# Eight semaphores in place of four for two weight matrices, and one for each of five small loads, in a transformer layer on eight cores

## The chip, the cores and the metric

The kernel runs on the 8 cores of one Trainium2 chip. Each core works by itself on two of the sixteen sequences. The metric is the device time of the slowest core, in microseconds (us).

## The reference

One layer: x is 16 sequences of 2048 tokens of width 2048.

```python
x = x + attn(layernorm(x), Wq, Wk, Wv, Wo)     # 16 heads, causal, ALiBi bias
x = x + ffn(layernorm(x), W, b, lora_A, lora_B, gate_w, gate_b)

def ffn(x, W, b, A, B, gate_w, gate_b):
    base = x @ W.T + b
    topk_logits, topk_idx = top_k(x @ gate_w.T + gate_b, 2)   # of 8 experts
    gates = softmax(topk_logits)
    xA = einsum('nd,erd->ner', x, A)                          # rank 16
    delta_all = einsum('ner,eor->neo', xA, B)
    return base + sum(take(delta_all, topk_idx) * gates)
```

The second residual branch is thus one 2048 x 2048 product and a LoRA update with a gate over 8 experts.

## The kernel before

`_build_seq` plans one sequence, and runs twice (s = 0 and 1). It has three blocks, each of which ends in a barrier of all engines.

Block A: layer norm, the transposes, and attention for 16 heads. The change does not touch it.

Block B (from the line `woT = ...` on) is the output projection. Wo is held whole in SBUF as bf16, and is loaded by 16 DMAs (L378) on GpSimd's queue, one for each chunk c of 128 input channels; each reads 1 MB of float32 and writes 512 KB of bf16. TensorE takes the 16 tiles of 128 tokens one after the other. For a tile it runs over the chunks c and, within a chunk, over four output groups og of 512 columns: 64 matmuls of 128 x 512 (L402) into four PSUM banks. Ahead of the matmul with og = 0 of the chunks 0, 4, 8 and 12 stands a wait on one of four semaphores s_wg, for all four DMAs of a group of four chunks. VectorE adds x (L413), GpSimd stores the tile to DRAM (L423). After the last store GpSimd waits for the two store semaphores and the four s_wg, and the barrier of L450 follows.

Block C is the feed-forward part. GpSimd first issues five small loads (L500): la (the LoRA matrix A, tile at), lb (B, tile bt), gw (the gate's weights), fb (the bias b) and gb (the gate's bias). All five count on one semaphore, s_dl. Then come the 16 DMAs of Wf (L506), grouped by four on s_wg as in block B. `_plan_ffn` plans the 16 token tiles. What TensorE does for a tile, in its order:

- 16 transposes (L897, tile ptc), which VectorE copies to cT (L903)
- the gate: 16 matmuls of 8 columns (L919, tile cpg) and one for the bias (L926). Each of the 16 waits for its quarter of cT, and the first also for the last reader of the PSUM tile and for s_dl
- x A: 16 matmuls of 128 columns (L940, tile cpx)
- `base_chunks(0)` and `base_chunks(1)`: 16 matmuls of 512 columns (L1054, tile cb) for each output group; those of group 0 wait at dc = 0, 4, 8, 12 for s_wg
- the spread of the gates (L1067, L1075), which waits for a chain of 22 small VectorE operations and one exponential
- `finish_og`: the bias row (L1093) and the LoRA product (L1099), then VectorE adds the residual (L1106)
- the same for the groups 2 and 3.

A wait is an instruction of its own in the engine's stream:

```python
def th(e, f=f, wl=wl, inc=inc, amt=amt):
    for (h, v) in wl:
        e.wait_ge(h, v)
    ins = f(e)
```

Nothing leaves out a wait that an earlier one has already made good, so every tile repeats those on s_wg and s_dl. Before any of this TensorE has nothing to do: its first matmul of block B needs Wo, and block C's needs the small loads.

## Time and profile before

| | us |
|---|---|
| median of the two timed runs | 4648.61 (4648.17 to 4649.06) |
| the profiled execution | 4654.17 |
| its span on the slowest core (core 1), first to last instruction | 4652.5 |
| spans of the eight cores | 4615.9 to 4652.5 |
| TensorE busy in the span | 3854.2 (83%) |
| TensorE idle before L402, for wo | 84.9 |
| TensorE idle before L1054, for wf | 66.8 |
| TensorE idle before L919, for gb | 53.3 |

The page shows the core that took longest. Durations of the sections below are from that one execution. A line of the timeline gives start, duration, engine, line, operation, out<-in and a count, and in brackets how long the engine had been idle and what ended that. A matmul's duration is from its start to its modelled end and overlaps the next one, so the distance of two starts tells the pace.

### The profile page before, as it was taken

Reading aid. Unit: us, or ns where it says so; the run is one execution under the profiler, and the core shown is the slowest. Engines: PE = TensorE matmul, PEld = TensorE weight load, DVE = VectorE, ACT = ScalarE, POOL = GpSimd, SP = SyncE. Lnnn points to the kernel's source line nnn. Section 1 sums busy time; section 2 is a strip of 40 time slices with the busy share of each in tenths; the row PEclk is TensorE's granted clock in tenths of the full one; section 3 lists DMA queues with packets and bytes.
Section 4 is the critical chain, followed back from the end, with each engine's and each line's share of the span. In section 5 each row is a group of like instructions: output and inputs, shape, how many; then the busy total and the mean of one; then the engine's idle time right before and its main releaser. Section 6 shows DMA issues by size and latency. Waiting matters only on the chain. (4 is left out here: it accounts for less than half of the span.)

```text
span 4652.5 us, 72317 instructions; the slowest of 8 cores (4615.9 to 4652.5 us)
## 1 busy us (share of the span) xinstructions
PE 3854.2 (83%) x18452; PEld 1817.7 (39%) x18452; DVE 1664.1 (36%) x4528; ACT 1140.7 (25%) x2606; POOL 543.4 (12%) x1106
## 2 busy tenths in 40 slices
PE   2889889989998696688828898899899986957888
PEld 1334444434443243344413344444344442423444
DVE  1334454445445111233313344543544451112333
ACT  5233342233223100011152333422332231000111
POOL 3111010011000101011131110100110001010110
PEclk9877877877787797788857778778878877977888
DMA  4111100110010646312141111001101106562121
GB/s 152 28 23 19 24 15 15 24 19 15 16 22 6 136 154 137 81 74 82 64 160 27 24 19 24 15 15 24 19 15 19 24 1 149 159 133 75 73 73 73
DMA packets 55564, 258.82 MB, mean 56 GB/s; under 512 B 13720, under 2 KB 13984, under 8 KB 34720
## 3 DMA queue, kind: packets, MB, share of 16 engines
q0 software_dynamic: 36464, 119.66, 13.1%
q1 hardware_dynamic: 14128, 100.98, 6.6%
q10 hardware_dynamic: 4608, 33.56, 2.1%
q8 instruction: 201, 3.29, 0.3%
q14 instruction: 163, 1.34, 0.1%
HBM read 273.15 MB, written 67.11 MB: 73 GB/s over the span
## 5 line engine op out<-in xcount | busy, mean ns | idle before, releaser
L803 ACT ACTIVATE prT<-dg,cstt 128x128 bf16<-128x128 f32 (+1 forms) x576 | 216.8, 387 | 1964.7 <-POOL dg L775 1660.9
L764 DVE TENSOR_SCALAR sp<-ps 128x512 f32<-128x512 f32 (+3 forms) x1104 | 628.3, 594 | 101.2 <-ACT prT L817 21.8
L755 PE MATMUL ps<-QT,KT 128*128 128x512 bf16 (+3 forms) x1104 | 492.1, 477 | 142.1 <-DVE sp L764 60.3
L698 PE MATMUL pz<-va,prT 128*128 128x129 bf16 x3652 | 552.9, 265 | 53.8 <-ACT prT L803 29.3
L1054 PE MATMUL cb<-wf,cT 128*128 128x512 bf16 x2048 | 518.2, 417 | 81.3 <-DMA wf<-wf 66.8
L828 ACT ACTIVATE prT<-sp,cstt 128x128 bf16<-128x128 f32 (+2 forms) x1368 | 578.1, 487 | 0.5 <-DVE sp L764 0.4
L402 PE MATMUL bp<-wo,zTt 128*128 128x512 bf16 x2048 | 457.9, 388 | 84.9 <-DMA wo<-wo 84.9
L611 PE MATMUL pp<-xnT,wv 128*128 128x512 bf16 x2048 | 495.4, 407 | 0.1
L698 PEld LDWEIGHTS pz<-va,prT 128*128 128x128 bf16 x3652 | 375.1, 103 | 276.8 <-issue 192.7
L611 PE MATMUL pp<-xnT,wq 128*128 128x512 bf16 x2048 | 447.3, 379 | 0.0
L611 PE MATMUL pp<-xnT,wk 128*128 128x512 bf16 x2048 | 447.2, 379 | 0.0
L775 POOL TENSOR_TENSOR dg<-sp,cstt 128x128 f32<-128x128 f32 x512 | 232.0, 453 | 1160.3 <-DVE sp L764 849.4
L1054 PEld LDWEIGHTS cb<-wf,cT 128*128 128x128 bf16 x2048 | 215.0, 105 | 368.5 <-issue 179.9
L402 PEld LDWEIGHTS bp<-wo,zTt 128*128 128x128 bf16 x2048 | 203.3, 100 | 338.9 <-issue 107.6
L611 PEld LDWEIGHTS pp<-xnT,wv 128*128 128x128 bf16 x2048 | 209.7, 103 | 275.1 <-issue 65.7
L611 PEld LDWEIGHTS pp<-xnT,wk 128*128 128x128 bf16 x2048 | 200.5, 98 | 241.5
L611 PEld LDWEIGHTS pp<-xnT,wq 128*128 128x128 bf16 x2048 | 200.3, 98 | 241.7
L755 PEld LDWEIGHTS ps<-QT,KT 128*128 128x128 bf16 x1104 | 112.6, 102 | 412.8 <-issue 409.6
L413 DVE TENSOR_TENSOR b<-bp,bx 128x512 f32<-128x512 f32 x128 | 79.5, 683 | 466.9 <-PE bp L402 466.9
L621 DVE CAST vT<-pp 128x512 bf16<-128x512 f32 x128 | 88.5, 691 | 408.5 <-PE pp L611 408.5
L320 PE MATMUL ptp<-idbt,prT 128*128 128x128 bf16 x512 | 74.8, 300 | 192.6 <-POOL prT L574 127.3
L628 DVE TENSOR_SCALAR QT<-pp 128x512 bf16<-128x512 f32 x128 | 88.5, 692 | 353.6 <-PE pp L611 353.6
(105 smaller groups left out, 2409.7 us busy)
## 6 DMA issues: line engine op xcount, KB each, us to landing
prT<-x SPq DMA_DIRECT2D x32, 1024.0 KB, 5.0
bx<-x SPq DMA_DIRECT2D x32, 1024.0 KB, 6.6
x2d<-b POOLq DMA_DIRECT2D x32, 1024.0 KB, 8.6
c<-x2d ACTq DMA_DIRECT2D x32, 1024.0 KB, 4.9
out<-co SPq DMA_DIRECT2D x32, 1024.0 KB, 4.1
wv<-wv POOLq DMA_DIRECT2D x32, 512.0 KB, 5.2
wq<-wq POOLq DMA_DIRECT2D x32, 512.0 KB, 5.2
wk<-wk POOLq DMA_DIRECT2D x32, 512.0 KB, 5.1
```

Of the source, the lines that this page charges most:

```text
L402: lambda e, i=i, b=b, c=c, og=og: e.matmul(po[4 * b + og][:, :], zT[:, c * SEQL + i * 128: c * SEQL + (i + 1) * 128], woT[:, c * D + og * 512:
L413: lambda e, b=b, og=og: e.tensor_tensor(x2b[b][:, og * 512:(og + 1) * 512], po[4 * b + og][:, :], xb[b][:, og * 512:(og + 1) * 512], ALU.add),
L611: lambda e, dc=dc, tg=tg, bk=bk, w_sb=w_sb: e.matmul(ppb[bk][:, :], w_sb[:, dc * DH:(dc + 1) * DH], xnT[:, dc * SEQL + tg * 512: dc * SEQL ...
L621: lambda e, tg=tg, bk=bk, dst=dst: e.tensor_copy(dst[:, tg * 512:(tg + 1) * 512], ppb[bk][:, :]),
L628: e.tensor_scalar(dst[:, tg * 512:(tg + 1) * 512], ppb[bk][:, :], scale, None, ALU.mult),
L698: lambda e, ps_=ps_, c=c, c0=c0, qt=qt: e.matmul(pz[qt % 2][:, 0:129], probsT[:, ps_: ps_ + 128], vaug[:, c * VSLOT: c * VSLOT + 129], sta ...
L755: lambda e, c=c, q0=q0, n=n, bank=bank: e.matmul(psc[bank][:, 0:n], KT[:, c * 128:(c + 1) * 128], QT[:, q0 * 128: q0 * 128 + n], start=Tru ...
L764: lambda e, n=n, bank=bank, buf=buf: e.tensor_scalar(spanb[buf][:, 0:n], psc[bank][:, 0:n], 1024.0, -1024.0, ALU.min, ALU.max),
L775: lambda e, buf=buf: e.tensor_tensor(diagb[:, :], spanb[buf][:, 0:128], cst[:, CST_CAUSALT:CST_CAUSALT + 128], ALU.add),
L803: soff=soff: e.activation(probsT[:, pslot:pslot + min(ncols, 128)], diagb[:, soff:soff + min(ncols, 128)] if ncols == 64 else diagb[:, 0:128],
L828: buf=buf, bcol=bcol: e.activation(probsT[:, pslot: pslot + ncols], spanb[buf][:, soff: soff + ncols], AF.Exp, bias=cst[:, bcol:bcol + 1]),
L1054: lambda e, bi=bi, dc=dc, og=og, bk=bk: e.matmul(b["pb"][bk][:, :], b["xnT2"][bi][:, dc * 128:(dc + 1) * 128], b["wfT"][:, dc * D + og * 5 ...
```

## The change

The 16 chunks of Wo and of Wf are waited for in eight groups of two, in place of four groups of four. The five small loads get a semaphore each, and another order: gw, gb, la, lb, fb in place of la, lb, gw, fb, gb. In the first tile of a sequence the gate's matmuls wait for gw and gb alone, x A for la, the bias row for fb and the LoRA product for lb; in the other 15 tiles no wait on these loads is left. At the end of block B GpSimd waits for eight s_wg in place of four, and at the end of block C for eight and five in place of four and one.

```diff
@@ block B
-                          inc=s_wg[c // 4], amt=16)
+                          inc=s_wg[c // 2], amt=16)
@@
-                        if og == 0 and c % 4 == 0:
-                            w.append((s_wg[c // 4], wo_tok[(c // 4) * 4 + 3]))
+                        if og == 0 and c % 2 == 0:
+                            w.append((s_wg[c // 2], wo_tok[(c // 2) * 2 + 1]))
@@
-            for _g in range(4):
+            for _g in range(8):
                 pg.wait("gpsimd", s_wg[_g], s_wg[_g].n)
@@ block C
-            for src, dst in (
+            lora_tok = []
+            for li, (src, dst) in enumerate((
+                    (dram["gw"].ap().rearrange("c p g -> p c g"),
+                     cb["gwt"][:, :].rearrange("p (c g) -> p c g", g=8)),
+                    (dram["gb"].ap(), cb["gbr"][:, :]),
                     (dram["la"].ap().rearrange("c p r -> p c r"),
                      cb["at"][:, :].rearrange("p (c r) -> p c r", r=128)),
                     (dram["lb"].ap(), cb["bt"][:, :]),
-                    (dram["gw"].ap().rearrange("c p g -> p c g"),
-                     cb["gwt"][:, :].rearrange("p (c g) -> p c g", g=8)),
-                    (dram["fb"].ap(), cb["fbr"][:, :]),
-                    (dram["gb"].ap(), cb["gbr"][:, :])):
-                pg.op("gpsimd", lambda e, src=src, dst=dst: e.dma_start(dst, src),
-                      inc=s_dl, amt=16)
-            lora_tok = s_dl.n
+                    (dram["fb"].ap(), cb["fbr"][:, :]))):
+                t = pg.op("gpsimd",
+                          lambda e, src=src, dst=dst: e.dma_start(dst, src),
+                          inc=sem["dls"][li], amt=16)
+                lora_tok.append((sem["dls"][li], t))
@@
-                          inc=sem["wg"][c // 4], amt=16)
+                          inc=sem["wg"][c // 2], amt=16)
@@ _plan_ffn, the gate
-                w.append((s_dl, lora_tok))
+                if i == 0:
+                    w.append(lora_tok[0])
+                    w.append(lora_tok[1])
@@ x A
+                if i == 0:
+                    w.append(lora_tok[2])
@@ base_chunks
-                if og == 0 and dc % 4 == 0:
-                    w.append((s_wg[dc // 4], wf_tok[(dc // 4) * 4 + 3]))
+                if og == 0 and dc % 2 == 0:
+                    w.append((s_wg[dc // 2], wf_tok[(dc // 2) * 2 + 1]))
@@ finish_og, bias row and LoRA product
-                      inc=s_pe)
+                      inc=s_pe,
+                      waits=[lora_tok[4]] if (i == 0 and og == 0) else [])
@@
-                      waits=[(s_dve, wxa_tok)] if first_delta else [])
+                      waits=([(s_dve, wxa_tok)] if first_delta else []) +
+                            ([lora_tok[3]] if (i == 0 and og == 0) else []))
```

How the instructions stand on TensorE at the start of block B (first tile, 64 matmuls), before:

```order
L402 MATMUL bp<-wo,zTt 128x512 [waits s_wg0]
L402 MATMUL bp<-wo,zTt 128x512 x15
L402 MATMUL bp<-wo,zTt 128x512 [waits s_wg1]
L402 MATMUL bp<-wo,zTt 128x512 x15
L402 MATMUL bp<-wo,zTt 128x512 [waits s_wg2]
L402 MATMUL bp<-wo,zTt 128x512 x15
L402 MATMUL bp<-wo,zTt 128x512 [waits s_wg3]
L402 MATMUL bp<-wo,zTt 128x512 x15
```

and the second half of that tile now (L404 is the same matmul):

```order
L404 MATMUL bp<-wo,zTt 128x512 [waits s_wg4]
L404 MATMUL bp<-wo,zTt 128x512 x7
L404 MATMUL bp<-wo,zTt 128x512 [waits s_wg5]
L404 MATMUL bp<-wo,zTt 128x512 x7
L404 MATMUL bp<-wo,zTt 128x512 [waits s_wg6]
L404 MATMUL bp<-wo,zTt 128x512 x7
L404 MATMUL bp<-wo,zTt 128x512 [waits s_wg7]
L404 MATMUL bp<-wo,zTt 128x512 x7
```

No matmul has moved; behind the last wait of the tile stand 8 in place of 16.

TensorE in the first tile of block C, from the gate to the end of `base_chunks(1)`, before:

```order
L919 MATMUL cpg<-gw,cT 128x8 [waits s_dve,s_dl]
L919 MATMUL cpg<-gw,cT 128x8 [waits s_dve] x15
L926 MATMUL cpg<-gb,onesbt 128x8
L940 MATMUL cpx<-cT,at 128x128 [waits s_dve] x16
L1054 MATMUL cb<-wf,cT 128x512 [waits s_dve,s_wg0]
L1054 MATMUL cb<-wf,cT 128x512 [waits s_dve] x3
...
L1054 MATMUL cb<-wf,cT 128x512 [waits s_dve,s_wg3]
L1054 MATMUL cb<-wf,cT 128x512 [waits s_dve] x19
```

and now:

```order
L926 MATMUL cpg<-gw,cT 128x8 [waits s_dve,s_dls0,s_dls1]
L926 MATMUL cpg<-gw,cT 128x8 [waits s_dve] x15
L933 MATMUL cpg<-gb,onesbt 128x8
L949 MATMUL cpx<-cT,at 128x128 [waits s_dve,s_dls2]
L949 MATMUL cpx<-cT,at 128x128 [waits s_dve] x15
L1063 MATMUL cb<-wf,cT 128x512 [waits s_dve,s_wg0]
L1063 MATMUL cb<-wf,cT 128x512 [waits s_dve]
...
L1063 MATMUL cb<-wf,cT 128x512 [waits s_dve,s_wg7]
L1063 MATMUL cb<-wf,cT 128x512 [waits s_dve] x17
```

Behind the last wait for wf stand 18 matmuls in place of 20. In the tiles after the first the gate's row reads `L926 MATMUL cpg<-gw,cT 128x8 [waits s_dve] x16`: s_dl is gone from it.

GpSimd from the last stores of block B to the first loads of block C, before:

```order
L423 DMA x2d<-b 128x2048 [waits s_dve] x14
L450 UNCONDITIONAL_BRANCH [waits s_dsb0,s_dsb1,s_wg0,s_wg1,s_wg2,s_wg3]
L109 UNCONDITIONAL_BRANCH [waits barrier_Pool_Activation_PE_DVE_SP_gather]
L500 DMA at<-la 128x16x128
L500 DMA bt<-lb 128x2048
L500 DMA gw<-gw 128x16x8
L500 DMA fb<-fb 1x16x128
L500 DMA gb<-gb 1x8x1
L506 DMA wf<-wf 128x2048 x16
```

and now:

```order
L425 DMA x2d<-b 128x2048 [waits s_dve] x14
L452 UNCONDITIONAL_BRANCH [waits s_dsb0,s_dsb1,s_wg0,s_wg1,s_wg2,s_wg3,s_wg4,s_wg5,s_wg6,s_wg7]
L109 UNCONDITIONAL_BRANCH [waits barrier_Pool_Activation_PE_DVE_SP_gather]
L504 DMA gw<-gw 128x16x8
L504 DMA gb<-gb 1x8x1
L504 DMA at<-la 128x16x128
L504 DMA bt<-lb 128x2048
L504 DMA fb<-fb 1x16x128
L510 DMA wf<-wf 128x2048 x16
```

The 21 loads are the same; gw and gb have moved ahead of la, and four waits have been added ahead of the barrier.

## Rows read from the trace of the kernel before

**Rows 1.** Cores: span and mean granted TensorE clock.

```profile
core 1: 4652.5 us, clock 0.812
core 3: 4615.9 us, clock 0.814
core 4: 4649.4 us, clock 0.811
core 5: 4627.6 us, clock 0.814
```

**Rows 2.** Waits of core 1: who waited for what, us, times, longest.

```profile
PE bp L402 <- DMA wo<-wo: 84.9, 8, 24.3
PE cb L1054 <- DMA wf<-wf: 66.8, 8, 10.7
PE cpg L919 <- DMA gb<-gb: 53.3, 2, 28.4
```

**Rows 3.** Timeline, TensorE, start of the first block B, core 1.

```profile
1562.50 6.29 PE L402 MATMUL bp<-wo,zTt 128*128 128x512 bf16 x16 [24.33 <-DMA wo<-wo]
1574.98 5.18 PE L402 MATMUL bp<-wo,zTt 128*128 128x512 bf16 x16 [6.19 <-DMA wo<-wo]
1587.94 5.52 PE L402 MATMUL bp<-wo,zTt 128*128 128x512 bf16 x16 [7.78 <-DMA wo<-wo]
1598.57 61.63 PE L402 MATMUL bp<-wo,zTt 128*128 128x512 bf16 x277 [5.10 <-DMA wo<-wo]
```

**Rows 4.** Windows around block B's load: us, busy us (count) of PE, PEld, DVE, ACT, POOL, granted clock, DMA share, GB/s.

```profile
1578.30:1580.10 1.80, 1.80 (x9) 0.67 (x7) 0.00 (x0) 0.00 (x0) 0.00 (x0) 1.00 1.11 175
1580.20:1587.90 7.70, 0.00 (x0) 0.00 (x0) 0.00 (x0) 0.00 (x0) 0.00 (x0) 0.81 1.02 169
1598.60:1602.00 3.40, 3.40 (x9) 1.26 (x10) 0.00 (x0) 0.00 (x0) 0.00 (x0) 0.51 0.00 0
1602.10:1606.00 3.90, 3.90 (x19) 1.76 (x18) 2.48 (x4) 0.00 (x0) 0.00 (x0) 1.00 0.00 0
```

**Rows 5.** Timeline, TensorE, start of the first block C, core 1.

```profile
1821.26 1.01 PE L897 MATMUL ptc<-idbt,cn 128*128 128x128 bf16 x8 [10.19 <-PEq L450]
...
1848.46 2.23 PE L919 MATMUL cpg<-gw,cT 128*128 128x8 bf16 x16 [24.94 <-DMA gb<-gb]
...
1850.75 2.19 PE L940 MATMUL cpx<-cT,at 128*128 128x128 bf16 x16
...
1893.37 7.27 PE L1054 MATMUL cb<-wf,cT 128*128 128x512 bf16 x20 [7.96 <-DMA wf<-wf]
```

**Rows 6.** Timeline, TensorE, first block C, core 3.

```profile
1814.16 1.01 PE L897 MATMUL ptc<-idbt,cn 128*128 128x128 bf16 x8 [10.17 <-PEq L450]
...
1825.15 2.23 PE L919 MATMUL cpg<-gw,cT 128*128 128x8 bf16 x16 [8.71 <-DMA gb<-gb]
...
1875.10 6.62 PE L1054 MATMUL cb<-wf,cT 128*128 128x512 bf16 x20 [10.24 <-DMA wf<-wf]
```

**Rows 7.** Windows, block C's loads, core 1: two of the first, two of the second.

```profile
1824.00:1834.00 10.00, 0.00 (x0) 0.00 (x0) 0.06 (x1) 0.00 (x0) 9.99 (x19) 0.50 1.18 113
1852.00:1884.00 32.00, 5.13 (x17) 1.87 (x17) 4.22 (x23) 1.49 (x2) 0.00 (x0) 0.50 0.99 167
1884.00:1893.30 9.30, 1.40 (x4) 0.22 (x2) 0.00 (x0) 0.00 (x0) 0.00 (x0) 0.50 0.13 27
4196.00:4212.10 16.10, 1.87 (x5) 0.54 (x5) 0.00 (x0) 0.00 (x0) 0.00 (x0) 0.50 0.17 33
```

**Rows 8.** Timeline, TensorE, a later tile of the second block C, core 1.

```profile
4479.79 0.61 PE L897 MATMUL ptc<-idbt,cn 128*128 128x128 bf16 x8
...
4481.96 2.11 PE L919 MATMUL cpg<-gw,cT 128*128 128x8 bf16 x16
4484.01 0.18 PE L926 MATMUL cpg<-gb,onesbt 1*128 1x8 bf16 x1
```

**Rows 9.** Critical chain, second block C: start, us, what.

```profile
4249.59 7.07 PE cb L1054 x32
```

**Rows 10.** Timeline, GpSimd, end of the first block B.

```profile
1813.69 0.53 POOL L423 DMA_DIRECT2D x2d<-b  x1 [13.29 <-DVE b L413]
1821.53 1.18 POOL L500 DMA_DIRECT2D at<-la  x1 [7.31 <-POOLq L450]
```

**Rows 11.** Timeline, GpSimd, the layer norm's column steps.

```profile
1638.17 0.21 POOL L540 TENSOR_SCALAR cc<-cc 128x1 f32<-128x1 f32 x1 [7.96 <-ACT cn L536]
1638.54 0.21 POOL L545 TENSOR_SCALAR cc<-cc 128x1 f32<-128x1 f32 x1 [0.16 <-POOL cc L540]
```

More of the change, by code:

```diff
@@ L160, in build_program @@
             wg=[Ctr(es.enter_context(nc.semaphore(f"s_wg{i}")))
-                for i in range(4)],
+                for i in range(8)],
+            dls=[Ctr(es.enter_context(nc.semaphore(f"s_dls{i}")))
+                 for i in range(5)],
             dxa=[Ctr(es.enter_context(nc.semaphore(f"s_dxa{i}")))
@@ L517, in _build_seq @@
                 pg.wait("sync", sem["dob"][_p], sem["dob"][_p].n)
-            for _g in range(4):
+            for _g in range(8):
                 pg.wait("gpsimd", sem["wg"][_g], sem["wg"][_g].n)
-            pg.wait("gpsimd", s_dl, s_dl.n)
+            for _l in range(5):
+                pg.wait("gpsimd", sem["dls"][_l], sem["dls"][_l].n)
             with nc.Block() as blk:
```

## The prediction

> **What bounds the kernel now.** I read the cores first. All eight run the same program, and their spans differ by 36.6 us (4652.5 on core 1, 4615.9 on core 3) at nearly the same granted clock [rows 1]; the metric is the slowest, so core 1 it is. Next the waits of core 1: TensorE stands 84.9 us for wo, 66.8 us for wf and 53.3 us for gb, each over the two sequences [rows 2]. That is 205 us of 4652.5, 4.4%, and it is all that this change can be about.
>
> Then the timeline of the two places. At the start of block B the four groups of chunks land at 1562.50, 1574.98, 1587.94 and 1598.57, and TensorE eats each group of 16 matmuls in 5 to 6 us and stands again [rows 3]. Between the landings the DMA engines are busy the whole time (share 1.02, 169 GB/s written, [rows 4]). So block B begins when the last chunk has landed, whatever is waited for before it. From there 277 matmuls run without a gap to 1660.20: TensorE is the bound from then on.
>
> Block C's start is the same picture. Its first TensorE work is at 1821.26, the gate starts at 1848.46 once gb is in, and the last group of wf opens 20 matmuls at 1893.37 [rows 5]: 72.1 us from the first to there. On core 3 the same stretch is 1875.10 - 1814.16 = 60.9 us, with the gate let go at 1825.15 [rows 6]. The windows say why core 1 is later: the engines move 167 GB/s at a share of 0.99 until 1884.00, and then only 27 GB/s at a share of 0.13 for 9.3 us more; in the second sequence the tail is 16.1 us at 33 GB/s [rows 7]. A share of 0.13 to 0.17 is two or three engines of 16. A few engines come late, and each semaphore counts all 16, so every group is held by them. It began with the small loads: the first window, which holds them, moves 113 GB/s though the engines are busy [rows 7].
>
> The Trainium skill, page "DMA: Bandwidth & Descriptors", section "Latency and other measured facts", says that two of the sixteen engines are usually slower where GpSimd's queue makes the descriptors, with contention at their descriptor rings as its best guess. By that rule the late engines stay late in any order of the same loads, which is my forecast; the trace agrees as far as the 0.13 goes, and it doesn't name an engine.
>
> **The change part by part.**
>
> Groups of two in block B. The last landing stays where it is, since the same 16 loads go through the same queue in the same order. What changes is how much waits behind it: 16 matmuls before, 8 now. The other 8 run while the last two chunks are still on their way, and TensorE is idle then anyway (5.10 us before 1598.57, [rows 3]). What are 8 matmuls worth? After 1598.60 the granted clock is 0.51, that is 1.2 GHz, for 3.40 us with 9 matmuls started; then 1.00, 2.4 GHz, with 19 in 3.90 us [rows 4]. That is 0.38 to 0.43 us each at the lower clock and about 0.205 to 0.216 at the higher. (The chain shows 32 matmuls in 7.07 us at the higher clock, with the last one's 0.38 in it: 6.69 / 31 = 0.216, [rows 9].) Lower bound: the clock is low at the last landing, as before, and must rise in the same way, so the matmuls dropped from the tail are those at 2.4 GHz, 8 x 0.216 = 1.7 us. Upper bound: the denser bursts leave the clock high at the last landing; then the first 9 run at 2.4 GHz too, and 8 x 0.216 + 9 x 0.21 = 3.6 us. Bursts of 8 matmuls at 1.2 GHz last 8 x 0.427 = 3.4 us and come about every 6 us (12.5 / 2), and in 1580.20 to 1587.90 the clock still averages 0.81 without a single matmul, so it doesn't fall at once [rows 4]. I take 2.3 us, nearer to the low end, which is what the rows show: 4.6 us over two sequences.
>
> The Trainium skill, page "TensorE: Matmul & The Clock Gate", section "HAM oscillation — how this bites in real kernels", speaks against small bursts: a loop whose compute between two DMA waits is shorter than the wait is throttled again in every round. By that rule block B gives its lower bound, and the sum below would be 1.2 us smaller; the 0.51 after each wait agrees.
>
> Groups of two in block C. 20 matmuls stand behind the last landing before, 18 now, so 2 x 0.216 = 0.43 us, or 2 x 0.427 = 0.85 if the two that go ran at the lower clock. I take 0.43: 0.9 us for two sequences.
>
> The small loads. gw and gb first lets the gate begin earlier, perhaps by the 10 to 20 us that core 1 waits longer than core 3 ([rows 5, 6]: 27.2 against 11.0 us). This is worth nothing by itself: gate and x A are done by 1852.94 (1850.75 + 2.19, [rows 5]), and the end of the stretch is the last landing at 1893.37. What is late next after the gate is wf, as it is now. The queue holds the same 21 loads, so that landing moves only if the late engines do; bounds: 11.2 us earlier per sequence (core 1 becoming core 3, 72.1 - 60.9) or as much later. I take 0.
>
> The wait that goes from 15 tiles of each sequence. In a later tile the 16 gate matmuls of 8 columns start from 4481.96 to 4484.01, 2.05 / 16 = 0.128 us apart, whereas the transposes, of 128 columns but with a wait only at every fourth, come 8 in 0.61 [rows 8], (0.61 - 0.22) / 7 = 0.056 apart. So it isn't the array that sets the gate's pace, but TensorE's sequencer, which handles one wait per matmul: 0.072 us for a wait at least (0.128 - 0.056), at most the whole 0.128. In this stretch a wait less is time gained, since from the last copy of cT to `base_chunks(0)` nothing else is late: the matmuls there are short. I take 0.10 us; 30 tiles: 3.0 us (2.2 to 3.8).
>
> The waits that are added on TensorE. In block B 4 more per tile, in block C 4 more, 256 in all. They stand among 512-column matmuls that start 0.216 us apart, and the sequencer needs 0.128 for matmul and wait together: 32 matmuls of block C with a wait at each take 7.07 us, full pace [rows 9]. Matmul and two waits are at most 0.26, with one wait or none at the next. Cost 0; if that cover were gone, 256 x 0.10 = 25.6 us, with the whole queue behind it. The waits for lb and fb in the first tile: the one ahead of the bias row is hidden, as TensorE stands behind it for VectorE's product; that ahead of the LoRA product adds at most 0.13, 0.1 taken, 0.2 for two sequences.
>
> The waits that are added on GpSimd. After its last store (1813.69) GpSimd waits for the landing, then for s_wg, and everybody else waits for it: TensorE's 10.19 us of idle time end with that barrier [rows 5, 10]. So 4 more waits here are on the path. No row shows one alone; two column steps with waits between them stand 0.16 apart [rows 11], which is the upper bound: 0 to 0.64 us, 0.3 taken, 0.6 for two. At the end of block C GpSimd is long done, and SyncE's last store decides: 0.
>
> Sum: 4.6 + 0.9 + 3.0 - 0.2 - 0.6 = 7.7 us. The profiled execution would go from 4654.17 to 4646.5; the median of the timed runs lies 5.6 us below that execution, so 4648.6 - 7.7 = 4640.9. Own range, from the ends of each term: 3.4 + 0.9 + 2.2 - 0.3 - 1.3 = 4.9 to 7.2 + 1.7 + 3.8 = 12.7, that is 4635.9 to 4643.7.
>
> **The rivals.**
>
> Slower: the order of the small loads makes the late engines later. gw is 128 x 16 pieces of 8 bf16 values (its row in the order says 128x16x8), 16 bytes each, and is now the first thing that all engines meet. If the tail of core 1 (9.3 and 16.1 us, [rows 7]) grows by half, 12.7 us come on top: 4640.9 + 12.7 = 4653.6. It decides from 3.9 us per sequence on (7.7 / 2), that is when the stretch of [rows 5] gets longer than 76 us. For it: 11.2 us of difference between cores with one program show that the tail is not fixed. Against it: the same bytes in pieces of the same size.
>
> Faster: the tail shrinks by half. Core 1 would gain 12.7 + 7.7 = 20.4 us, to 4628.2; about there core 5 and its like take over as the slowest (4627.6, [rows 1], less their own 7.7). Same evidence, other sign; with gw done first the lag may be spread over la and lb.
>
> The waits are not hidden on TensorE: 4640.9 + 25.6 = 4666.5. Against it the 7.07 us of [rows 9].
>
> The change doesn't do what it says: the two halves of a group of four land together, as the late engines bring them, so that the last wait leaves as much behind it as before. Then blocks B and C give nothing: 4640.9 + 5.5 = 4646.4. Against it: the last four chunks take 10.63 us to come after the four before [rows 3], so two of them should take about half.
>
> **How the numbers follow.** Forecast 0.61, slower tail 0.17, shorter tail 0.13, waits not hidden 0.04, groups landing together 0.05. The predicted time is the forecast's, 4640.9. The range is 4630 to 4652: it holds the forecast's own and the groups that land together, and the nearer part of both tail cases; outside are the unhidden waits and the far parts of the two, some 0.2. Over 2% either way would be 93 us, about what a measurement of this kernel can tell from no change; no case comes near it: 0.01 faster, 0.98 within, 0.01 slower. Under that bound I still expect it to be a little faster.
>
> **What would show it.** Right: at block B's start eight bursts of 8 matmuls, the last landing as far from the block's first load as before, and the second tile begun 8 matmuls behind it; at block C's start the gate let go well before 27 us, and the last landing still near 72 us from the first transpose on core 1; in later tiles the gap between transposes and gate shorter by some 0.1 us; matmuls 0.216 apart in both blocks; the barrier of block B 0.3 us longer. Wrong: a stretch over 76 us or under 68 on the slowest core; another core being the slowest by more than 10 us; "issue" gaps in the middle of the 512-column matmuls.

## The result, and the profile after

The changed kernel takes 4636.1 us (median of 12 runs) against 4652.2 us (median of 11) for the kernel before on the same chip: ratio 0.9962, 95% interval 0.9951 to 0.9972. By the ratio that is 17.7 us less (13 to 23 by the interval). Forecast were 7.7 us less. The two medians take in every run, but runs in which one die was disturbed are left out of every ratio here, and where too few were left, no ratio is given and the spans of the undisturbed cores are compared.

The cores of the changed kernel, span and clock:

```profile
core 1: 4621.7 us, clock 0.815
core 7: 4632.5 us, clock 0.814
```

The slowest is now core 7, not core 1, and the slowest core fell from 4652.5 [rows 1] to 4632.5. The eight spans lie between 4610.0 and 4632.5, 22.5 us apart where they were 36.6 apart. So two things happened: the cores got faster, by 12.9 us in the mean of the eight, and they came closer together. Which core is the slowest differs from one execution to the next, so the step from core 1 to core 7 means nothing by itself. The narrowing does: in the 40 undisturbed executions of the kernel before that were taken beside the experiments, the slowest core stands 14.8 ± 0.4 us above the mean of the eight, and in 8 of the changed kernel 10.1 ± 0.6.

The waits of core 7 (engine, tile, line, who it waits for: us, times, longest):

```profile
PE cb L1063 <- DMA wf<-wf: 85.3, 16, 8.2
PE bp L404 <- DMA wo<-wo: 74.8, 16, 17.6
```

There are 16 waits for each matrix in place of 8, and the wait for gb (53.3 us in [rows 2]) is no longer among the large ones. The wait for wf has grown from 66.8 to 85.3 us. That is no loss: TensorE reaches wf earlier and waits there instead, as the timeline of core 7 shows (first sequence, TensorE; starts of blocks B and C):

```profile
1593.16 3.57 PE L404 MATMUL bp<-wo,zTt 128*128 128x512 bf16 x8 [2.27 <-DMA wo<-wo]
1598.80 11.43 PE L404 MATMUL bp<-wo,zTt 128*128 128x512 bf16 x44 [2.07 <-DMA wo<-wo]
...
1820.12 1.01 PE L902 MATMUL ptc<-idbt,cn 128*128 128x128 bf16 x8 [10.46 <-PEq L452]
...
1825.57 2.28 PE L926 MATMUL cpg<-gw,cT 128*128 128x8 bf16 x16 [3.18 <-DMA gb<-gb]
...
1835.15 2.25 PE L949 MATMUL cpx<-cT,at 128*128 128x128 bf16 x16 [7.18 <-DMA at<-la]
...
1843.79 1.01 PE L1063 MATMUL cb<-wf,cT 128*128 128x512 bf16 x2 [6.39 <-DMA wf<-wf]
...
1881.54 1.01 PE L1063 MATMUL cb<-wf,cT 128*128 128x512 bf16 x2 [5.42 <-DMA wf<-wf]
...
1886.63 6.95 PE L1063 MATMUL cb<-wf,cT 128*128 128x512 bf16 x18 [4.08 <-DMA wf<-wf]
```

Block B begins in bursts of 8, and the last of them opens the steady run. The gate starts 5.45 us after the first transpose (27.2 in [rows 5]), x A now waits for la, and 18 matmuls stand behind the last landing, which comes 66.5 us after the first transpose (72.1 in [rows 5]). The barrier of block B: TensorE idles 10.46 us where it idled 10.19 [rows 5]. The same place on GpSimd:

```profile
1812.28 0.53 POOL L425 DMA_DIRECT2D x2d<-b  x1 [13.28 <-DVE b L415]
1820.36 1.18 POOL L504 DMA_DIRECT2D gw<-gw  x1 [7.55 <-POOLq L452]
```

It waits 7.55 us in place of 7.31 [rows 10].

The slow end of the load (the tail) is still there. Windows of core 7, columns as in [rows 4]:

```profile
1824.00:1834.00 10.00, 2.25 (x17) 1.76 (x17) 0.17 (x1) 0.00 (x0) 8.80 (x17) 0.50 0.98 107
1846.00:1880.00 34.00, 5.06 (x10) 1.04 (x10) 0.00 (x0) 0.00 (x0) 0.00 (x0) 0.50 1.03 169
1880.00:1886.60 6.60, 1.01 (x2) 0.21 (x2) 0.00 (x0) 0.00 (x0) 0.00 (x0) 0.50 0.51 97
```

107 GB/s while the small loads are on their way (113 in [rows 7]), 169 in the middle, and 97 GB/s at half the DMA share over the last 6.6 us, against 27 and 33 GB/s over 9.3 and 16.1 us in [rows 7].

To see where the time went on all cores, I took the starts of TensorE's matmuls in the profiled execution of each kernel and averaged five distances over the undisturbed cores and both sequences (16 values; 8 in e3 and e5). They are worked out from the traces, not rows of them. In the table e is the time from the start of the second tile to the start of the sixteenth, and a tile lasts from its first transpose to that of the next:

| us | a: last wo landing to first transpose of C | b: first transpose to gate (largest) | c: first transpose to last wf landing (largest; spread) | d: last landing to tile 2 | e: the 14 tiles after | tiles over 28.4 us, per sequence |
|---|---|---|---|---|---|---|
| before | 223.27 | 18.4 (30.7) | 65.2 (72.7; 5.0) | 18.94 | 387.6 | 1.38 |
| after | 221.10 | 5.5 (8.1) | 64.1 (69.0; 2.2) | 18.17 | 383.0 | 0.06 |
| e1 groups alone | 221.12 | 19.1 (27.9) | 65.8 (73.5; 4.1) | 18.20 | 384.6 | 0.50 |
| e2 order alone | 223.07 | 15.2 (24.2) | 62.7 (69.7; 2.9) | 18.84 | 387.6 | 1.38 |
| e3 wait gone alone | 223.41 | 16.0 (24.5) | 62.3 (68.9; 4.2) | 19.02 | 384.0 | 0.25 |
| e4 wait three times | 223.27 | 19.4 (26.7) | 65.5 (72.5; 4.4) | 18.59 | 389.7 | 2.00 |
| e5 groups in C alone | 223.12 | 19.7 (30.4) | 66.3 (74.4; 4.6) | 18.20 | 385.6 | 0.88 |
| e6 after, waits in first tiles | 221.22 | 5.8 (10.8) | 62.6 (66.9; 2.1) | 18.50 | 382.4 | 0.06 |
| e7 after, long pieces | 220.87 | 3.4 (4.2) | 59.0 (60.7; 1.4) | 18.13 | 383.1 | 0.12 |
| e8 after, late la, lb, fb | 221.22 | 8.5 (17.4) | 57.3 (64.2; 3.4) | 20.46 | 383.9 | 0.25 |
| e9 before, long pieces | 223.16 | 10.2 (12.1) | 58.7 (60.6; 1.3) | 18.90 | 387.8 | 1.44 |
| e10 = e7 + e6 | 221.47 | 3.4 (4.3) | 59.9 (61.4; 1.4) | 18.46 | 382.8 | 0.06 |
| e11 = e10 + e8 | 221.17 | 3.4 (4.3) | 54.7 (56.8; 1.3) | 19.94 | 382.6 | 0.00 |
| e12 after, three waits back | 221.22 | 5.9 (8.5) | 63.7 (68.0; 2.5) | 18.22 | 392.4 | 3.12 |

Standard errors are about 0.2 in a and d, 0.3 to 1.6 in c (1.3 before, 0.6 after), 0.1 to 0.6 in e. From before to after, both sequences: 4.3 us in a, 1.5 in d, 9.4 in e, and 2.2 in c, which is no more than its error (2.8). Against that, the last landing of wo comes later than before: by 1.2 us in the first sequence, and by 3.6 us after the last tile in the second, of which some 2.3 lie in the attention, which the change doesn't touch. I have no cause for this. In sum that is 12.6 us, and 0.2 more behind the last tile; the mean profiled span fell by 12.9. The largest term, e, was forecast at 3.0.

### The profile page after: what moved, and what is told of

Its sections match the earlier page's. It is cut to its first block and busy times, and to the rows that moved or that the text cites. A ratio compares the mean times of both kernels' runs of the same rounds, so it can differ in the third digit from the quotient of the medians.

```text
span 4632.5 us, 72575 instructions; the slowest of 8 cores (4610.0 to 4632.5 us)
## 1 busy us (share of the span) xinstructions
PE 3857.7 (83%) x18452; PEld 1816.1 (39%) x18452; DVE 1663.3 (36%) x4528; ACT 1138.2 (25%) x2606; POOL 543.3 (12%) x1106
## 5 line engine op out<-in xcount | busy, mean ns | idle before, releaser
L769 DVE TENSOR_SCALAR sp<-ps 128x512 f32<-128x512 f32 (+3 forms) x1104 | 628.1, 594 | 99.6 <-ACT prT L822 22.5
L760 PE MATMUL ps<-QT,KT 128*128 128x512 bf16 (+3 forms) x1104 | 489.8, 474 | 142.7 <-DVE sp L769 60.9
L1063 PE MATMUL cb<-wf,cT 128*128 128x512 bf16 x2048 | 516.3, 415 | 100.4 <-DMA wf<-wf 85.3
L404 PE MATMUL bp<-wo,zTt 128*128 128x512 bf16 x2048 | 468.1, 393 | 74.8 <-DMA wo<-wo 74.8
L404 PEld LDWEIGHTS bp<-wo,zTt 128*128 128x128 bf16 x2048 | 204.0, 100 | 338.3 <-issue 110.9
L616 PEld LDWEIGHTS pp<-xnT,wv 128*128 128x128 bf16 x2048 | 209.7, 103 | 275.0 <-issue 65.2
```

Of the source, the lines that this page charges most:

```text
L404: lambda e, i=i, b=b, c=c, og=og: e.matmul(po[4 * b + og][:, :], zT[:, c * SEQL + i * 128: c * SEQL + (i + 1) * 128], woT[:, c * D + og * 512:
L616: lambda e, dc=dc, tg=tg, bk=bk, w_sb=w_sb: e.matmul(ppb[bk][:, :], w_sb[:, dc * DH:(dc + 1) * DH], xnT[:, dc * SEQL + tg * 512: dc * SEQL ...
L760: lambda e, c=c, q0=q0, n=n, bank=bank: e.matmul(psc[bank][:, 0:n], KT[:, c * 128:(c + 1) * 128], QT[:, q0 * 128: q0 * 128 + n], start=Tru ...
L769: lambda e, n=n, bank=bank, buf=buf: e.tensor_scalar(spanb[buf][:, 0:n], psc[bank][:, 0:n], 1024.0, -1024.0, ALU.min, ALU.max),
L1063: lambda e, bi=bi, dc=dc, og=og, bk=bk: e.matmul(b["pb"][bk][:, :], b["xnT2"][bi][:, dc * 128:(dc + 1) * 128], b["wfT"][:, dc * D + og * 5 ...
```

## Experiments

The spans below are means over the undisturbed cores of all runs, with their standard error; before is 4634.0 ± 0.6 (between 4632.9 and 4634.9 on every occasion), after 4623.1 ± 1.0. The stages of a kernel are from one profiled execution of it.

### The parts alone: e1 to e5

**e1, the groups of two alone**, in both blocks, with their waits at the barrier:

```diff
-                          inc=s_wg[c // 4], amt=16)
+                          inc=s_wg[c // 2], amt=16)
...
-                        if og == 0 and c % 4 == 0:
-                            w.append((s_wg[c // 4], wo_tok[(c // 4) * 4 + 3]))
+                        if og == 0 and c % 2 == 0:
+                            w.append((s_wg[c // 2], wo_tok[(c // 2) * 2 + 1]))
```

> Only the groups of two (eight s_wg in place of four), the small loads as before. Theory A (the sum of the prediction): the last landings stay, 8 matmuls fewer stand behind block B's and 2 behind block C's, four more waits at each barrier: 4.6 + 0.9 - 0.6 = 4.9 us faster, ratio 0.9989. Rival (it is the landings that move, and the groups give nothing): 1.000. If the added waits on TensorE are not hidden: 1.004.

**e2, the order of the small loads alone**, all five still on s_dl:

```diff
+                    (dram["gw"].ap().rearrange("c p g -> p c g"), ...),
+                    (dram["gb"].ap(), cb["gbr"][:, :]),
                     (dram["la"].ap().rearrange("c p r -> p c r"), ...),
                     (dram["lb"].ap(), cb["bt"][:, :]),
-                    (dram["gw"].ap().rearrange("c p g -> p c g"), ...),
-                    (dram["fb"].ap(), cb["fbr"][:, :]),
-                    (dram["gb"].ap(), cb["gbr"][:, :])):
+                    (dram["fb"].ap(), cb["fbr"][:, :])):
```

> Only the order of the small loads (gw, gb, la, lb, fb), still on one semaphore that every tile waits for. Theory A: the queue holds the same loads, the last landing of wf stays, ratio 1.000. Rival (the order shortens the tail of the late DMA engines): the longest stretch from the first transpose of block C to the last landing of wf falls from 72 us to 69 or below, 3 to 6 us per sequence, ratio 0.9975 to 0.9987.

**e3, the wait on s_dl only in the first tile**, and **e4, that wait three times in every tile**, both in the kernel before:

```diff
# e3
-                w.append((s_dl, lora_tok))
+                if i == 0:
+                    w.append((s_dl, lora_tok))
# e4
-                w.append((s_dl, lora_tok))
+                w += [(s_dl, lora_tok)] * 3
```

> Only the wait on s_dl taken out of the tiles 1 to 15. Theory A: 0.106 us less per tile between transposes and gate, nothing else, 30 x 0.106 = 3.2 us, ratio 0.9993. Theory C (the period of a tile stands in step with the clock's changes, and the 0.1 us decides whether tiles of 29 us occur): tiles over 28.5 us vanish from the blocks C, 7 to 12 us in all, ratio 0.9975 to 0.9985.

> The reverse: the wait on s_dl stands three times at the head of the gate in every tile. Theory A: 2 x 0.106 us per tile more, 32 tiles: 6.8 us slower, ratio 1.0015. Theory C: the tiles' period moves away from where it was, and the number of tiles over 28.5 us changes by more than the 6.8 us can explain, in either direction.

**e5, the groups of two in block C alone** (block B as before).

> Groups of two in block C alone; block B and the small loads as before. Theory C (the start of the tiles within the clock's changes is set by the ramp after the last landing of wf, and 18 in place of 20 matmuls behind it move that start): the 14 tiles after the second begin take some 3 us less per sequence than before's 387.6 (mean of the clean cores), tiles over 28.4 us fall from 1.4 to about 0.5 per sequence, and nothing changes in block B; ratio 0.9985. Rival (block B's groups did it): 14 tiles as before, 387 us, ratio 0.9998.

Measured:

| | ratio to before (95%) | mean span |
|---|---|---|
| e1 | 0.9965 (0.9934 to 0.9997) | 4623.6 ± 1.3 |
| e2 | 0.9966 (0.9921 to 1.0011) | 4631.8 ± 1.3 |
| e3 | 1.001 (0.9942 to 1.0079) | 4623.5 ± 1.3 |
| e4 | 1.000 (0.9947 to 1.0054) | 4640.6 ± 1.4 |
| e5 | none | 4632.4 ± 1.9 |

Whole-kernel times tell little here: the intervals of e2, e3 and e4 all hold 1. For e3 the ratio and the span don't even point the same way: two of the seven runs behind its ratio took 4701 and 4705 us, the other five 4635.7 to 4646.6. Nor do the parts add up: in the mean span e1 and e3 alone are 10.4 and 10.5 us below before, and the whole change 10.9. The stages tell more. Column a moves with block B's groups alone: 221.12 in e1, 223.12 in e5, 223.27 before. Column d moves with block C's groups: 18.20 in both. So far each part does about what it was costed at.

Column e does not. e1 adds waits to the 14 tiles and takes none away, and still they are 3.0 us shorter. e3 takes one wait from each, and they are 3.6 us shorter where one wait is worth 14 x 0.1 = 1.4. One execution of each is not the reason: the kernels whose tiles are those of before (before, e2, e9) lie at 387.6, 387.6 and 387.8, and after and e7, whose tiles are the same, at 383.0 and 383.1. What happens can be seen tile by tile. A tile has two stretches of 32 matmuls at L1054, one for the output groups 0 and 1 and one for 2 and 3. The kernel before, second block C of core 1, TensorE:

```profile
4276.92 7.07 PE L1054 MATMUL cb<-wf,cT 128*128 128x512 bf16 x32 [0.37 <-DVE co L1106]
...
4285.51 0.61 PE L897 MATMUL ptc<-idbt,cn 128*128 128x128 bf16 x8 [0.25 <-DVE co L1106]
...
4292.01 8.63 PE L1054 MATMUL cb<-wf,cT 128*128 128x512 bf16 x32
...
4304.70 8.75 PE L1054 MATMUL cb<-wf,cT 128*128 128x512 bf16 x32 [0.72 <-DVE co L1106]
...
4314.57 0.61 PE L897 MATMUL ptc<-idbt,cn 128*128 128x128 bf16 x8
```

The second stretch takes 7.07 us in one tile, at 4276.92, and 8.75 in the next, at 4304.70. The first stretch takes 8.63 us at 4292.01, and that is not peculiar to this tile: in the ordinary tiles of the kernel before it takes 8.46 us on average and the second 7.27, in those of the changed kernel 8.57 and 7.10. The tile from 4285.51 to 4314.57 is 29.06 us long, and the one behind it 28.04; an ordinary tile is 27.4. Windows of the same core, columns as in [rows 4], in the second stretch of 7.07, in a first stretch, and in the second stretch of 8.75:

```profile
4276.90:4283.90 7.00, 6.98 (x32) 3.11 (x32) 0.51 (x1) 3.95 (x6) 1.75 (x6) 1.00 0.00 0
...
4292.00:4300.50 8.50, 8.49 (x33) 3.55 (x33) 4.23 (x23) 0.20 (x1) 0.00 (x0) 0.81 0.28 93
...
4304.70:4309.00 4.30, 4.30 (x13) 1.65 (x14) 0.45 (x1) 1.93 (x4) 1.16 (x6) 0.60 0.00 0
4309.00:4313.40 4.40, 4.40 (x22) 1.85 (x20) 0.00 (x0) 0.00 (x0) 1.95 (x1) 1.00 0.00 0
```

In the slow one the granted clock is 0.60 for the first 4.3 us, mostly the lower level (1.2 GHz), though TensorE is busy all that time; then it is 1.00 again. Both second stretches are the same 32 matmuls, and the other engines do work of the same kind beside them. So every tile meets the lower clock once, around its gate and its first stretch; now and then one meets it again in its second stretch. Here that costs 29.06 + 28.04 - 2 x 27.4 = 2.3 us over two tiles. The kernel before has 1.38 long tiles a sequence, e3 0.25, e4 2.00, the changed kernel 0.06.

The time at the lower level tells the same more evenly. In the 14 tiles it is 100.3 us a sequence before, 95.8 after, 96.4 in e3 and 102.4 in e4. What a microsecond of it costs can be estimated from the windows above: 0.40 of the clock missing over 4.30 us is 3.4 us at the lower level, and the stretch is 1.68 us longer (8.75 - 7.07), so about 0.5. For e3 that makes 1.9 us and 1.5 for the waits, 3.4 of 3.6; from before to after 2.2 and 1.5, 3.7 of 4.6. In e4 it doesn't fit: 1.0 and 3.0 would be 4.0 more, and the 14 tiles are 2.1 longer. There the price of the waits alone is nearer, and the mean span, 6.6 us above before, is what the additive theory expected (6.8).

Column c in e2 is 62.7 with a spread of 2.9, against 65.2 with 5.0. That alone would say little, as e3, which changes no load, has 62.3. Taken together, the five kernels with the old order and short pieces (before, e1, e3, e4, e5; 64 values) have a mean of 65.2 ± 0.6 and 16 values over 69.0; the four with the new order (after, e2, e6, e12; 64 values) have 63.3 ± 0.3 and one over 69.0. As e2 keeps the one semaphore, it is the order that pulls the late cores in, and the mean landing by some 2 us. In whole executions the slowest core of e2 stands 10.2 us above the mean of the eight, that of e1 16.8.

### The added waits: e6

In the changed kernel, the waits on s_wg only in the first tile of each block:

```diff
-                        if og == 0 and c % 2 == 0:
+                        if i == 0 and og == 0 and c % 2 == 0:
...
-                if og == 0 and dc % 2 == 0:
+                if i == 0 and og == 0 and dc % 2 == 0:
```

> The changed kernel, with the waits on s_wg only in the first tile of each sequence, in both blocks. If the added waits are hidden behind the 512-column matmuls, as predicted: 64 matmuls of block B still take 13.8 us, the 14 tiles of block C stay at 383 us, except for one s_wg wait at the head of base_chunks(0), where the sequencer is the bound: 0.1 us per tile less, 381.5; ratio to the kernel before 0.9958 to 0.996. If they are not hidden: 3 us or more less per block.

Ratio to before 0.9956 (0.9933 to 0.9978), mean span 4616.5 ± 1.5. The stage that these waits are in, e, is 382.4 against 383.0, 0.5 us with an error of 0.3: eight waits among 512-column matmuls cost some 0.04 us a tile, and under 0.1 even with twice the error added. Block B is as long with them as without (221.10, 221.22). The rest of the 6.6 us in the mean span stands in no stage that holds such a wait: 3 of it are two times the 1.5 us in c, which the edit doesn't touch. For the rest I have no cause.

### Why the tail: e7, e9, e8

la and gw are read in pieces of 512 and 32 bytes (one for each partition and chunk), and written as 256 and 16. In e7 they lie in DRAM by partition, so that each partition is one piece of 8192 or 512 bytes; this is the layout of two inputs, and nothing else changes. e9 is the same in the kernel before. Which of the two inputs matters more, neither run can tell.

```diff
-    la_d = nc.dram_tensor("la", [NDC, P, 128], F32, kind="ExternalInput")
+    la_d = nc.dram_tensor("la", [P, NDC * 128], F32, kind="ExternalInput")
-    gw_d = nc.dram_tensor("gw", [NDC, P, 8], F32, kind="ExternalInput")
+    gw_d = nc.dram_tensor("gw", [P, NDC * 8], F32, kind="ExternalInput")
...
-                    (dram["gw"].ap().rearrange("c p g -> p c g"), ...),
+                    (dram["gw"].ap(), cb["gwt"][:, :]),
...
-                    (dram["la"].ap().rearrange("c p r -> p c r"), ...),
+                    (dram["la"].ap(), cb["at"][:, :]),
```

> The changed kernel with la and gw laid out by partition in DRAM, so that their loads are 128 long pieces each in place of 2048 of 512 and of 32 bytes. Theory D (the small pieces cost the DMA engines time and make a few of them late): the last landing of wf comes 6 us earlier or more after the first transpose of block C (64.1 to 58 or below, mean of clean cores), and its spread over the cores shrinks under 2 us; ratio to the kernel before 0.9935. Rival (the late engines are late for another reason): last landing stays within 1.5 us of 64, the spread too, ratio 0.996.

> The kernel before, with nothing changed but la and gw laid out by partition in DRAM (128 long pieces each). Theory D (the small pieces make the late engines): the gate is let go below 12 us after the first transpose on every core (18.4 mean, 30.7 worst before), the last landing of wf comes at 59 to 60 us with a spread under 2 us (65.2 and 5.0 before), the slowest core gains twice its excess, and the metric falls by 20 us or more, ratio 0.9955. Rival (the excess has another cause, and in the changed kernel it was the own semaphores that took the spread away): last landing 63 or more, spread above 3 us.

e7: ratio 0.9938 (0.9916 to 0.9961), mean span 4612.2 ± 1.0. e9: 0.9960 (0.9939 to 0.9980), 4625.3 ± 0.7. Column c falls from 64.1 to 59.0 (5.1 us, where 6 or more were expected) and from 65.2 to 58.7, and its spread from 2.2 and 5.0 to 1.4 and 1.3: no core is over 60.7 now, and core 3 of before, the one with the shortest span, had 60.9 in the first sequence [rows 6]. Core 1 of e7, TensorE:

```profile
1818.63 1.01 PE L900 MATMUL ptc<-idbt,cn 128*128 128x128 bf16 x8 [10.45 <-PEq L452]
...
1822.77 2.28 PE L924 MATMUL cpg<-gw,cT 128*128 128x8 bf16 x16 [1.86 <-DMA gb<-gb]
...
1879.32 6.64 PE L1061 MATMUL cb<-wf,cT 128*128 128x512 bf16 x18 [3.94 <-DMA wf<-wf]
```

and its windows while the small loads run and just before the last landing:

```profile
1822.00:1832.00 10.00, 4.49 (x33) 3.43 (x33) 1.66 (x9) 0.00 (x0) 7.97 (x16) 0.50 0.97 149
...
1870.00:1880.00 10.00, 1.69 (x4) 0.57 (x5) 0.00 (x0) 0.00 (x0) 0.00 (x0) 0.50 0.83 154
```

149 GB/s at the start at a share of 0.97, where core 7 of the changed kernel has 107 at 0.98, and the DMA engines are busy nearly to the end. In e9, the kernel before with long pieces, the start and the end of the load on core 1 read:

```profile
1822.00:1830.00 8.00, 1.71 (x15) 1.12 (x13) 1.70 (x4) 0.00 (x0) 8.00 (x16) 0.50 0.71 113
...
1870.00:1880.00 10.00, 1.87 (x4) 0.51 (x4) 0.00 (x0) 0.00 (x0) 0.00 (x0) 0.50 1.05 186
...
1872.70:1882.00 9.30, 0.73 (x2) 0.01 (x1) 0.00 (x0) 0.00 (x0) 0.00 (x0) 0.50 0.88 161
```

At the start 113 GB/s as in [rows 7], but at a share of 0.71 in place of 1.18. Over the last 9.3 us ahead of the last landing at 1882.02 the share is 0.88 with 161 GB/s, where [rows 7] has 0.13 and 27. So the small pieces leave a few engines behind, by an amount that differs from core to core, and every wait for wf behind them pays for it. That it is a few engines is read from the share, as no view tells the engines apart. The order in which the pieces come (e2) changes how far.

e8 asks for the other half: la, lb and fb are issued after wf, and x A of the first tile moves behind `base_chunks(1)`.

```diff
+            for li, (src, dst) in small[:2]:
+                load_small(li, src, dst)
...
+            for li, (src, dst) in small[2:]:
+                load_small(li, src, dst)
...
+        if i > 0:
+            x_a()
...
+        if i == 0:
+            x_a()
```

> The changed kernel with la, lb and fb issued after wf, and in the first tile of each sequence x A after base_chunks(1). Theory D: the 2048 pieces of la and the 0.5 MB of lb no longer stand ahead of wf: last landing 5 to 7 us earlier, and la lands under the 16 matmuls of base_chunks(1) or up to 2 us behind them; ratio 0.9945. If the last landing is set by the rate of the queue alone, 2 MB of 18: the same 5 us; if la then lands later than base_chunks(1) ends by 4 us or more, ratio 0.996 as the changed kernel.

No ratio; mean span 4615.9 ± 2.5, two undisturbed runs of 4623.3 and 4631.6. Column c is 57.3, 6.8 less than after, with a spread of 3.4 (gw's 32-byte pieces are still first), and d is 20.46, 2.3 more: x A now stands on the path behind the last landing.

### Versions beyond the changed kernel: e10, e11

e10 is e7 with e6's edit; e11 has e8's as well.

> The changed kernel with both the layout by partition and the waits on s_wg in the first tile alone. If the two gains add: mean of the cores 4623.1 - 10.9 - 6.6 = 4605.6 us, of which the second part is in part the luck of the last landing; 14 tiles of block C 382.4 to 382.6; ratio 0.993. If the second gain was luck: as with the layout alone, 4612, ratio 0.9938.

> The same, with la, lb and fb issued after wf and x A after base_chunks(1) in the first tile. la, lb: 2 MB read of 18 stand no longer ahead of wf: last landing 5 us earlier than the 59.0 of the layout alone, 54; x A then costs 1 to 2.3 us on the path, or waits for la. Net 2.5 to 4 us per sequence: ratio 0.9918. Rival (la lands too late, as wf's last pieces and la's end together): x A waits 3 us or more behind base_chunks(1), ratio 0.993 as without.

e10: 0.9937 (0.9914 to 0.9959), mean span 4614.5 ± 0.7, no better than e7. e11: 0.9936 (0.9898 to 0.9973), mean span 4607.6 ± 1.3, undisturbed runs 4613.5 to 4616.8 (median 4615.3) against 4649.1 for before beside it. Core 7 of e11, TensorE:

```profile
1819.99 1.01 PE L907 MATMUL ptc<-idbt,cn 128*128 128x128 bf16 x8 [10.41 <-PEq L452]
...
1876.84 6.78 PE L1073 MATMUL cb<-wf,cT 128*128 128x512 bf16 x18 [5.63 <-DMA wf<-wf]
1883.45 1.06 PE L956 MATMUL cpx<-cT,at 128*128 128x128 bf16 x16
```

The last landing is 56.9 us after the first transpose, 9.6 us sooner than on core 7 of the changed kernel; x A behind it costs 1.5 us (19.94 - 18.46 in column d). e11 beats both kernels: some 30 us under before by the ratio, with the wide interval of few runs, and 26.4 us in the mean span (4634.0 - 4607.6). By the intervals the ratios of e7, e10 and e11 can't be told apart, and e11's falls short of the 0.9918 that was expected; its mean span is 4.6 us below e7's.

### Does a wait cost more than itself: e12

e3 and e4 changed the tiles of the kernel before. e12 puts three waits into the gate of tiles 1 to 15 of the changed kernel, on a load that has landed long ago:

```diff
                 if i == 0:
                     w.append(lora_tok[0])
                     w.append(lora_tok[1])
+                else:
+                    w += [lora_tok[0]] * 3
```

> The changed kernel with three waits on the landed gw put at the head of the gate in the tiles 1 to 15: 0.32 us per tile on the path. Additive theory: the 14 tiles go from 382.9 to 387.4 us, and tiles over 28.4 us stay near 0.06 per sequence; whole kernel 9.5 us slower than the changed one. Theory C (a tile just over the 27.3 us that it locks to drifts until TensorE's clock is low in its second half): long tiles come back, 1 to 2 per sequence, as in the kernel before and with e4, and the 14 tiles take 388.5 to 390.

No ratio; mean span 4641.8 ± 1.6, 18.7 us more than after. Column e is 392.4 ± 0.1, more than either theory expected (387.4, or 388.5 to 390). At 0.106 us a wait, three in each of 14 tiles make 4.5 us: 383.0 + 4.5 = 387.4. The other 5.0 us go with 3.12 long tiles a sequence in place of 0.06. Core 1 of e12, TensorE:

```profile
4255.25 8.47 PE L1065 MATMUL cb<-wf,cT 128*128 128x512 bf16 x32
...
4267.40 8.83 PE L1065 MATMUL cb<-wf,cT 128*128 128x512 bf16 x32 [0.38 <-DVE co L1119]
...
4296.02 8.57 PE L1065 MATMUL cb<-wf,cT 128*128 128x512 bf16 x32 [0.72 <-DVE co L1119]
```

The first of the three is a first stretch, and 8.47 us is ordinary for it. The other two are second stretches in tiles that follow each other: no wait was added to them, and they take 8.83 and 8.57 us where an ordinary tile takes 7.07 [rows 9]. The time at the lower level in the 14 tiles is 105.8 us a sequence, 10.0 more than after; at 0.5 us each that makes 5.0, and with 4.5 for the waits that is 9.5, where 9.4 are measured. With that the series on waits at the gate is: one fewer 0.25 long tiles (384.0), before 1.38 (387.6), two more 2.00 (389.7); and in the changed kernel 0.06 (383.0), three more 3.12 (392.4). A theory in which each wait adds its own price and nothing more fails at both ends of it (e3, e12) and holds roughly in the middle (e4).

## Why the prediction was right and where it was wrong

The direction, the class (within 2%) and the range of 4630 to 4652 held. The size did not: 7.7 us against 17.7, and the sum's own range, 4.9 to 12.7, doesn't hold the measured 13 to 23. The wide range held because it took in the nearer part of the shorter tail. By its own steps:

**Groups of two in block B** (2.3 us a sequence, less 0.3 for the barrier, so 2.0): right. Column a fell by 2.17 us, in e1 by 2.15, and in e5, which leaves block B out, by 0.15 ± 0.2. With the barrier's waits added back that is 2.4, between the ends of 1.7 and 3.6. Mostly the clock is low at the last landing in bursts of 8 as well, as on core 7 of the changed kernel:

```profile
1598.80:1602.20 3.40, 3.40 (x9) 1.20 (x10) 0.93 (x2) 0.00 (x0) 0.00 (x0) 0.50 0.00 0
```

But in 3 of the 16 landings after, and in none before, the granted clock is 1.00 over these 3.4 us. So the rule by which the prediction had block B give its lower bound fits 13 of the 16. (It said that the 0.51 after each wait agrees; [rows 4] show it after the last wait alone.)

**The barrier's four waits** (0.3): right. 10.19 to 10.46 us on TensorE and 7.31 to 7.55 on GpSimd, some 0.06 to 0.07 us a wait; on the mean of all cores TensorE's idle time grew by 0.17, from 10.34 to 10.51.

**Groups of two in block C** (0.43 a sequence): somewhat low. Column d fell by 0.77 in all of after, and by 0.74 in e1 and e5, near the other bound (0.85), as if the two matmuls that left the tail ran at the lower clock.

**The wait gone from 30 tiles** (0.10 us each, 3.0 in all): the step that failed, and most of the miss. The wait itself was priced right: from the first of a tile's transposes to its gate the median over the tiles fell from 2.176 to 2.070 us, 0.106. That "a wait less is time gained" and nothing more was wrong. The 14 tiles lost 4.7 us a sequence, of which 14 x 0.106 = 1.5 are the wait; 4.5 us less at the lower clock are worth some 2.2 by the estimate above, and 1.0 stays open. That the change in the tiles can be much larger than the waits in them is shown by e3 and e12, in both directions. The same term was missing from the groups: e1 has 0.50 long tiles for 1.38 and e5 0.88, though their tiles hold more waits. There the start of the block differs; that this is the reason was not tested. Why one tile meets the lower level again in its second stretch and its neighbour doesn't was not settled.

**The waits added on TensorE** (0): right, some 0.5 us a sequence (e6). The rival that they aren't hidden (25.6 us) is out. The row that the prediction leaned on, 7.07 us for 32 matmuls [rows 9], is a second stretch, and the added waits stand in the first, which runs at a pace of its own; only e6 tests them.

**The small loads** (the gate earlier, worth nothing by itself; the last landing unmoved): the gate held, with 5.5 us in place of 18.4. The landing did not. On the mean of before and after it hardly moved, 64.1 against 65.2 ± 1.3, but over all kernels with either order it came some 2 us earlier (63.3 against 65.2). And the metric is the slowest core: the largest c went from 72.7 to 69.0. Two of the prediction's own signs of being wrong appeared: the stretch on the slowest core is 66.5 us, under 68, and core 7 is slower than core 1 by 10.8 us, though the second says little where the slowest core changes from one execution to the next. The rival of a shorter tail came true in part. By the Trainium skill, page "DMA: Bandwidth & Descriptors", section "Latency and other measured facts", two engines are usually slower on GpSimd's queue, which made me hold the lateness fixed. e9 shows that it isn't: on the same queue, with the same bytes in long pieces, the share over the last 9.3 us is 0.88 in place of 0.13. The same page's section "Why small descriptors are slow (HBM only)" names a fixed overhead for each packet, 27% at 256 bytes; the trace agrees in direction, with 107 GB/s in the changed kernel against 149 in e7 while the small loads run, at nearly the same share.

Put together, for the mean of the cores in the profiled executions: 7.7, plus 6.4 for the tiles (9.4 - 3.0), 0.3 for block B (4.3 - 4.0), 0.8 for block C's tail (1.5 - 0.7) and 2.2 for the landing, less the 4.8 by which wo lands later, is 12.6 us, where 12.9 were measured. Over all undisturbed runs the mean fell by 10.9. The rest of the change in the metric is the spread between the cores, a term that the prediction had at nothing: the slowest stands 10.1 us above the mean in place of 14.8, 4.7 us. That makes 15.6 to 17.6, and the ratio says 17.7 (13 to 23).

Rivals that fell: the slower tail (c above 76 us: the largest is 69.0), and the groups that land together (the bursts of 8 start 5.6 us apart, 1593.16 and 1598.80).

## What to carry to other kernels

Where a short loop body runs many times on TensorE, price an instruction taken from it from the distance of two tiles over a whole block and not from one gap: tenths of a microsecond changed here how many tiles ran a second part of their matmuls at the lower clock. Where the wait for a large load ends at a DMA share far below 1, look at what small pieces went through the queue ahead of it: a contiguous layout for two small inputs gained as much alone (0.9960) as the whole change (0.9962). And where the metric is the slowest core, ask of every part what it does to the spread between cores and not only to the mean.

## What the runs showed of the hardware

- A wait that is already made good costs TensorE 0.106 us at 8-column matmuls, and some 0.04 us for eight of them among 512-column matmuls.
- The granted clock can drop to 0.60 over 4.3 us of matmuls that keep TensorE busy. Every tile had one such part (first stretches of 8.6 us in place of 7.1); a second one made tiles of 29.06 and 28.04 us for 27.4. Three waits of 0.1 us in each tile brought 3.12 tiles over 28.4 us a sequence in place of 0.06.
- On some cores 32-byte and 512-byte pieces at the head of GpSimd's queue leave DMA engines behind for the 16 MB that follow: the last landing is 5.1 to 6.5 us sooner a sequence, and its spread between cores falls from 5.0 to 1.3 us, when the same bytes come in long pieces.
- Four more waits ahead of a barrier cost 0.2 to 0.3 us.
